# Two transformer blocks on one core: normalised tokens written once, low halves of the stacks moved to GpSimd, idle products on TensorE, and a new order table

## The edit

1. **Normalised tokens once.** `normalised_tokens` writes 192 channels once (two instructions in place of four). The second transpose of each token tile then fills 64 partitions. `split_high` becomes two copies (64x256 and 128x256), and DVE reads the high half of channels 128 to 191 from partitions 0 to 63 and writes the low half to 64 to 127.
2. **Low halves on POOL.** `stack_low` moves from DVE's list to POOL's, unchanged.
3. **Constant key rows later.** ACT copies `hot` after it has split slot 0's tokens.
4. **Last two slots on DVE.** Normalised tokens of the perceptron in slots 14 and 15 are written by DVE (`DVE_TAIL = 2`).
5. **Idle products.** `keep_clock` issues float32 products of a 128x128 tile of ones into a PSUM bank that nobody reads at that time: 28 before the first fold, 10 before slot 0's queries and keys, 20 before slot 1's transposes, 10 before slot 15's `mx`, 5 before its h0.
6. **Another table.** All ticks of `USES`, `WORK`, `ONCE` and of the setup are new, and `MOVES` shifts a stretch of single slots by a few ticks.

```diff
+DVE_TAIL = 2
...
-                        sb(f"rstd{k}", [128, 2]), sb(f"xn{k}", [128, 2, C + 64]), sb(f"XH{k}", [128, 2, NT], F32R),
+                        sb(f"rstd{k}", [128, 2]), sb(f"xn{k}", [128, 2, C]), sb(f"XH{k}", [128, 2, NT], F32R),
...
+        MOVES = {("prepare", 0): 1, ("attend", 15): -2, ("mlp", 2): 4, ("mlp", 14): 5, ("mlp", 1): 1,
+                 ("prepare", 1): -2, ("attend", 8): -1, ("mlp", 15): 2, ("prepare", 3): -1}
+
+        CLOCK = {"fold": 28, ("qk0", 0): 10, ("x", 1): 20, ("mx", SLOTS - 1): 10, ("h0", SLOTS - 1): 5}
...
+            group = "mlp" if name in MLP else "attend" if name in ATTEND else "prepare"
+            return table[layer(n)][name] + TICKS * n + MOVES.get((group, n), 0)
...
-                for dst, c0 in ((b.xn[:, t, 0:C], 0), (b.xn[:, t, C:C + 64], 128)):
-                    last = tensor_scalar(dst, X[:, 2 * i + t, c0:C], b.mv[:, t, 0:1], b.rstd[:, t:t + 1],
-                                         ALU.subtract, ALU.mult)
+                last = tensor_scalar(b.xn[:, t, :], X[:, 2 * i + t, :], b.mv[:, t, 0:1], b.rstd[:, t:t + 1],
+                                     ALU.subtract, ALU.mult)
...
-                v.tensor_tensor(b.XH[64:128, 1, 0:NT], bank[64:128, NT:2 * NT], b.XH[64:128, 1, 0:NT].bitcast(F32),
+                v.tensor_tensor(b.XH[64:128, 1, 0:NT], bank[0:64, NT:2 * NT], b.XH[0:64, 1, 0:NT].bitcast(F32),
...
-            def stack_low(n, t, keys):
-                dve.wait_ge(e.hi, hi_done(n, t, keys))
...
+            def stack_low(n, t, keys):
+                pool.wait_ge(e.hi, hi_done(n, t, keys))
...
-                copy(b.XH[:, :, 0:NT], bank.rearrange("p (r t) -> p r t", r=2)).then_inc(ev.xh, 1)
+                copy(b.XH[0:64, 1, 0:NT], bank[0:64, NT:2 * NT])
+                copy(b.XH[:, 0, 0:NT], bank[:, 0:NT]).then_inc(ev.xh, 1)
...
+            def perceptron_tokens(n):
+                if n >= SLOTS - DVE_TAIL:
+                    normalised_tokens(dve, v.tensor_scalar, m, NP, n)
...
+            def keep_clock(products):
+
+                for _ in range(products):
+                    mm(ps[:, S_BANK + 1, 0:128], ones[:], ones[:], start=True, stop=True)
+
+            pe.wait_ge(S.ones, 1)
+            keep_clock(CLOCK["fold"])
```

More of the change, by code:

```diff
@@ L1 @@
-from collections import namedtuple
+from collections import defaultdict, namedtuple
 from contextlib import ExitStack
@@ L85, in build @@
         ident = sb("ident", [128, 128])
+        ones = sb("ones", [128, 128])
         cos_t = sb("cos_t", [128, 2, HD])
@@ L176, in build @@
         ready_setup = sem("ready_setup")
[L179 removed]
+        S = events("setup", "cleared lnb fold_qkv fold_fc1 wq wf b_qk b_v b_fc1 scales bare bareT vkeys vvals hot ones")
         SCORES = -58
@@ L216, in tick @@
+        EARLY = ("stats", "inv_std", "xn", "xe")
         def tick(table, name, n):
[L217 to L226, removed]
+            group = "mlp" if name in MLP else "attend" if name in ATTEND else "prepare"
+            return table[layer(n)][name] + TICKS * n + MOVES.get((group, n), 0)
@@ new lines, in build @@
+        USE_AT, WORK_AT = defaultdict(list), defaultdict(list)
+        for name, at in ONCE.items():
+            USE_AT[at].append((name, 0))
+        for l in range(2):
+            for name in USES[l]:
+                for n in range(B * l, B * l + B):
+                    USE_AT[tick(USES, name, n)].append((name, n))
+            for name in WORK[l]:
+                for n in range(B * l, B * l + B):
+                    if n or name not in EARLY:
+                        WORK_AT[tick(WORK, name, n)].append((name, n))
@@ L238, in uses_due @@
         def uses_due(g):
-            once = [(u, 0) for u, s in ONCE.items() if s == g]
-            return [(u, due(l, g, s)) for l in range(2) for u, s in USES[l].items() if due(l, g, s) is not None] + once
+            return USE_AT.get(g, [])
         def work_due(g, names):
-            return [(w, due(l, g, WORK[l][w])) for l in range(2) for w in names
-                    if w in WORK[l] and due(l, g, WORK[l][w]) is not None
-                    and not (w in EARLY and due(l, g, WORK[l][w]) == 0)]
+            found = WORK_AT.get(g, [])
+            return [(w, n) for l in range(2) for name in names for w, n in found if w == name and layer(n) == l]
         ORDER = [use for g in range(FIRST, LAST + 1) for use in uses_due(g)]
@@ L816, in split_high, with window_rows @@
                     act.wait_ge(used, k * n)
-                copy(b.XH[:, :, 0:NT], bank.rearrange("p (r t) -> p r t", r=2)).then_inc(ev.xh, 1)
+                copy(b.XH[0:64, 1, 0:NT], bank[0:64, NT:2 * NT])
+                copy(b.XH[:, 0, 0:NT], bank[:, 0:NT]).then_inc(ev.xh, 1)
+            def window_rows():
+                act.wait_ge(hot_in, 16)
+                for p in range(2):
+                    copy(KM[p][64:128, :, :], hot[64:128, :].unsqueeze(1).broadcast_to([64, NH, NK]))\
+                        .then_inc(S.hot, 1)
             def stack_high(n, t, keys):
@@ L934, in _ @@
             act.dma_start(W2[:], layers[0].w2).then_inc(w2_in, 16)
-            act.wait_ge(hot_in, 16)
-            for p in range(2):
-                copy(KM[p][64:128, :, :], hot[64:128, :].unsqueeze(1).broadcast_to([64, NH, NK])).then_inc(S.hot, 1)
             for g in range(FIRST, LAST + 1):
@@ L998, in image_tokens @@
                     normalised_tokens(pool, g_.tensor_scalar, e, NA, n)
+            def stack_low(n, t, keys):
+                l = layer(n)
+                src, qs = (QKa, QS0) if l == 0 else (QK, QS)
+                pool.wait_ge(e.hi, hi_done(n, t, keys))
+                if keys:
+                    last = g_.tensor_tensor(KS[:, t, :, 32:48], heads(src[:, t, C:]), KS[:, t, :, 0:16].bitcast(F32),
+                                           ALU.subtract)
+                else:
+                    last = g_.tensor_tensor(qs[:, t, :, 16:32], heads(src[:, t, 0:C]), qs[:, t, :, 0:16].bitcast(F32),
+                                           ALU.subtract)
+                    if l == 1:
+                        last = g_.tensor_tensor(
+                            qs[:, t, :, 96:96 + 2 * WS].rearrange("p h (a j) -> p a h j", a=2),
+                            G[:, 2 * t:2 * t + 2, :, 0:WS],
+                            qs[:, t, :, 64:64 + 2 * WS].bitcast(F32).rearrange("p h (a j) -> p a h j", a=2),
+                            ALU.subtract)
+                    if l == 1 and t == 1:
+                        pool.wait_ge(e.qrel, n - B + 1)
+                        last = g_.tensor_tensor(qs[:, 1, :, 124:127], Mr, qs[:, 1, :, 92:95].bitcast(F32), ALU.subtract)
+                last.then_inc(e.lo, 1)
             def clear():
```

69 lines of the change are left out of this document (33 added, 36 removed), and 30 rows, old and new, of tables (USES, WORK).

## What the kernel has to compute

```python
h = layer_norm(x); qkv = h @ w_qkv + b_qkv            # per window
layer 0: q, k = rotary(q, rope), rotary(k, rope)
layer 1: attn += rel_h[..., :, None] + rel_w[..., None, :]   # from q and two tables
out = softmax(q * hd ** -0.5 @ k^T) @ v @ w_proj + b_proj
x = x + gamma_1 * out                                  # gamma in layer 0 alone
x = x + gamma_2 * (gelu(layer_norm(x) @ w_fc1 + b_fc1) @ w_fc2 + b_fc2)
...
```

## The kernel as it stood

| | |
|---|---|
| median of three runs | 606.36 us (604.7 to 607.12) |
| the profiled execution | 607.85 us, span of its instructions 606.1 us |
| PE busy | 520.5 us (86%), weight loads 463.8 us |
| DVE busy | 407.9 us (67%) |
| ACT busy | 363.4 us (60%) |
| POOL busy | 233.9 us (39%) |
| granted TensorE clock, mean | 0.924 of full speed |

### Profiler output for the unedited kernel

How to read it: one execution, slowest core, us unless ns; L and a number is a source line. 1 busy time by engine, 2 the same in 40 slices (tenths; PEclk the granted TensorE clock), 3 DMA queues, 4 the chain that set the end, 5 groups by cost and what they waited for, 6 DMA issues and landing times.

```text
span 606.1 us, 13291 instructions
## 1 busy us (share of the span) xinstructions
PE 520.5 (86%) x4686; PEld 463.8 (77%) x4686; DVE 407.9 (67%) x1002; ACT 363.4 (60%) x744; POOL 233.9 (39%) x300
## 2 busy tenths in 40 slices
PE   2446987799988989999999999999999998977845
PEld 1345876688987879898888889898989887866735
DVE  3587889678797585887777778787878684512020
ACT  0423346474554656587979696969696977644301
POOL 8025225443553553352718090808172404042130
PEclk9957779999798999999999999999999998979768
DMA  7310005000000000000000001000000000000000
GB/s 190 108 30 1 2 2 139 2 1 2 2 1 2 2 2 1 2 3 2 2 2 4 1 13 40 2 3 16 1 18 2 13 4 16 1 15 15 1 13 13
DMA packets 11055, 10.43 MB, mean 17 GB/s; under 512 B 3664, under 2 KB 9456, under 8 KB 10992
## 3 DMA queue, kind: packets, MB, share of 16 engines
q1 hardware_dynamic: 9264, 6.79, 4.2%
q10 hardware_dynamic: 1728, 2.81, 1.7%
HBM read 7.75 MB, written 1.57 MB: 15 GB/s over the span
## 4 chain that ended last, share of the span: by engine, by line
issue 44%; POOL 29%; PE 15%; DVE 6%; SPq 2%; ACT 2%; DMA 1%; POOLq 0%; ACTq 0%; DVEq 0%
POOL xna L333 11%; POOL xnm L333 7%; PE ps L1086 4%; POOL XB L984 3%; PE ps L1144 2%; POOL QKab L969 2%; POOL XB L993 2%; POOL rstdm L960 2%; PE ps L1289 1%; PE ps L1158 1%; SPq L376 1%; PE ps L1211 1%; POOL rstda L960 1%; DVE mneg L711 1%; DMA QS<-in_hot 1%
## 5 line engine op out<-in xcount | busy, mean ns | idle before, releaser
L711 DVE TENSOR_REDUCE mneg<-ps 98x2 f32<-98x392 f32 x192 | 107.4, 561 | 29.5 <-PE ps L1158 26.9
L873 ACT ACTIVATE PT<-ps 98x392 f32<-98x392 f32 x192 | 93.2, 492 | 55.6 <-PE ps L1211 53.5
L956 POOL TENSOR_SCALAR vepsm<-mvm 128x2 f32<-128x2 f32 x16 | 3.3, 209 | 256.1 <-DVE mvm L569 256.1
L1158 PE MATMUL ps<-KM,QT 128*98 128x196 f32 x384 | 78.0, 286 | 5.8 <-DVE mneg L711 3.6
L1211 PE MATMUL ps<-QT,KM 128*98 128x196 f32 x384 | 80.8, 296 | 0.0
L333 POOL TENSOR_SCALAR xna<-X,mva,rstda 128x192 f32<-128x192 f32 (+1 forms) x56 | 73.8, 1330 | 1.1
L1086 PE MATMUL ps<-WQ,XHa 128*128 128x384 f32 (+2 forms) x320 | 65.2, 311 | 10.0 <-DVE XHa L586 8.4
L1086 PE MATMUL ps<-XHm,WF 128*128 128x256 f32 x384 | 69.3, 299 | 3.4 <-DVE XHm L586 3.4
L1289 PE MATMUL ps<-W,GT 128*128 128x192 f32 x384 | 66.1, 329 | 5.0 <-ACT PET L903 2.2
L1289 PEld LDWEIGHTS ps<-W,GT 128*128 128x128 f32 x384 | 62.0, 190 | 7.2 <-ACT GT L915 4.5
L1158 PEld LDWEIGHTS ps<-KM,QT 128*98 128x98 f32 x384 | 53.9, 176 | 12.2 <-issue 3.9
(11 more groups left out here) (157 smaller groups left out, 1085.1 us busy)
## 6 DMA issues: line engine op xcount, KB each, us to landing
X<-in_x SPq DMA_DIRECT2D x8, 94.5 KB
out<-X SPq DMA_DIRECT2D x8, 94.5 KB
W<-in_w ACTq DMA_DIRECT2D x1, 576.0 KB, 6.1
W<-in_w SPq DMA_DIRECT2D x1, 576.0 KB, 3.8
raw<-in_w ACTq DMA_DIRECT2D x1, 384.0 KB, 3.5
raw<-in_w ACTq DMA_DIRECT2D x2, 192.0 KB, 4.6
raw<-in_w SPq DMA_DIRECT2D x1, 384.0 KB, 4.7
raw<-in_w SPq DMA_DIRECT2D x2, 192.0 KB, 5.0
```

Of the source, the lines that this page charges most:

```text
L711: v.tensor_reduce(mneg[n % 2][0:CH, 0:2 * NH].rearrange("p (t h) -> p t h", t=2)[:, :, h], bank[0:CH, 0:2 * NM].rearrange("p (t k) -> p t ...
L873: a.activation(PT[:, at % (2 * GROUP), :], ps[0:CH, ST_BANK + h % 2, 0:2 * NM], ACT.Exp)\
L1158: last = mm(ps[0:CH, S_BANK + h % 2, NM * t:NM * t + NM], QT[p][:, h, CH * t:CH * t + CH], KM[p][:, h, 0:NM], start=True, stop=True)
```

## Expected

Bounds: in-order queues, DVE's above all, up to 250 us, PE's own work to 504, then a chain of steps. Gains 4.4 + 1.0 + 3 + 4 + 6.7 = 19.1 from 607.85, less 1.5, gave 587 us; range 575 to 602.

## On the chip

Change in run time: -5.5%.

The changed kernel takes **573.06 us** (median of four runs, 570.78 to 575.75) against 606.38 us of the kernel before: a ratio of 0.945 (0.941 to 0.950). The profiled execution took 571.97 us with a span of 569.8.

A forecast was written before the change was run, and what follows sets the result against it.

The forecast's parts named there:

- Start: Slot 0's first projection: with the key rows copied behind ACT's split, PE starts at 20.93 instead of 25.31, 4.4 us earlier.
- The clock: Idle products raise PE's clock: 1.0 us gained in slot 0's projections and 1.2 us in slot 15's h.
- Low halves on POOL: Subtractions moved off DVE: 3 us gained in layer 0 (bounds 0 and 9.8), 0 in layer 1 (−14 to +6).
- the table: New ticks for every step: taken as 0 us, with 1 us per slot either way.
- Prices on POOL: POOL's two-input instructions: 0.59 to 0.74 us for 192 columns, 1.03 to 1.30 for 336.
- my marks of a wrong forecast: PE's stack transposes wait for POOL, the 28 products run past 13 us, or slots 8 to 11's period moves over 1 us.
- my mark of 1: Slots 8 to 11: the forecast is wrong if their period moves by more than 1 us.
- The rival of POOL held up by DVE: Layer 1: POOL's subtractions take 1.8 us each beside DVE, costing 35 us over eight slots; 622 us, chance 0.07.
- DVE 375 us busy: DVE's whole busy time: near 375 us, from 407.9 less eight times 1.42 and 2.6.
- Tokens at `mx`: PE's waits for the perceptron's tokens: 4 us gained at seven waits; all such waits fall from 18.6 to below 9 us.
- the end: Slots 13 to 15: 6.0 us from faster tokens, 1.2 from the clock, less 0.5; 6.7 us gained (bounds 3 to 10).
- the middle opens: Rival: with DVE relieved, eleven slots in the full and half-full stage each come 1 us earlier; 576 us, chance 0.13.

## Review

### Why the prediction was wrong, step by step

- **Start: right.** 4.4 us were forecast for slot 0's projection, 4.88 came (25.31 to 20.43). The 28 products were done at 10.51, the fold's 192-wide pairs took 0.59, and nothing waited for the key rows.
- **The clock: the step that failed.** The sum had 1.0 us at the start and 1.2 at the end, where idle products stand. The lower level had to be priced all along: its stretches lay among PE's waits all the way to 228 us and again from 508, and half of that time went. By the split 14.3 us were measured for the 2.2 (12.9 by the products' spacing, and some 4 of it may be the choice of the execution). The other terms of the sum, 19.1 − 2.2 = 16.9, are about what PE's waits fell by, 17.4. As each term went otherwise (below), a part of this agreement is luck; the kernel without table, low halves and idle products is the cleaner case: 4.4 + 4 + 6.0 = 14.4 us of waits forecast, 15.6 measured, and 16.4 of clock on top. Which waits bring back the clock I can't say: the kernel after without idle products has 21.0 us less of waits and 8.4 less of clock.
- **Low halves on POOL, and the table: two terms that can't be priced apart.** 3 + 0 us were forecast, 5.5 measured for the pair; but the low halves cost 10.8 under the old table, outside the 0 to 9.8 us gained that I had as bounds in layer 0. I had looked at what is queued behind POOL's new waits and named the attention bias and the perceptron's norm; the next slot's tokens, which PE waits for, I left out. The table's 0 us failed for the same reason, and its 1 us per slot either way just about covers what was measured (14.7 us lost, 16.3 gained): its worth is in that order.
- **Prices on POOL: right for 192 columns, below the forecast for 336.** The subtractions of 128x192 took 0.62 to 0.67 us on average, those of 128x336 0.87 where 1.03 to 1.30 stood. Of my marks of a wrong forecast one was met, though by little: stack transposes did wait for POOL, 5.3 us in slots 0 to 2, and their weight loads 3.6 us in layer 1. In layer 1 the last low half came at most 0.6 us ahead of the transposes; the period of slots 8 to 11 rose from 31.3 to 32.2 us, by 0.9, just inside my mark of 1. The rival of POOL held up by DVE didn't come; the reverse did, in the kernel with tokens written twice.
- **DVE 375 us busy: wrong,** 386.6. I took 0.354 us for each subtraction that leaves, 32 us in all; the low halves alone take 18.7 us of DVE (405.3 busy with them there, under the new table). In DVE's row of the kernel before such instructions start 0.27 apart and overlap:

```profile
36.11 0.35 DVE L641 TENSOR_TENSOR KS<-QKab,KS 128x192 fp32r<-128x192 f32 x1
36.38 0.34 DVE L632 TENSOR_TENSOR VE<-ps,b_qkv 60x192 f32<-60x192 f32 x1
36.65 0.34 DVE L644 TENSOR_TENSOR QS<-QKab,QS 128x192 fp32r<-128x192 f32 x1
```

- **Tokens at `mx`, and the end.** The waits fell further than to 9 us, to 4.2. From slot 12's mx to the end the lead over the kernel before grew from 25.5 to 36.3 us, 10.8 where I had 6.7 and 10 as the upper bound. Behind 504 us the lower level added 10.8 us before and 4.8 after, 6.0 less where I had 1.2; that is the excess. DVE's two token writes took 1.20 us in slots 14 and 15 where I had 0.74. By slot 4's mx the lead was already 26.2 us. What the single writes gave slots 1 to 7 through `xna` had no term, though POOL had spent 37.8 us on their second writes. The chain that ended last, on the page of before, names `xna` first; no run here takes it alone, so its share is open.

```profile
POOL xna L333 11%; POOL xnm L333 7%; PE ps L1086 4%; POOL XB L984 3%; PE ps L1144 2%; POOL QKab L969 2%; POOL XB L993 2%; POOL rstdm L960 2%; PE ps L1289 1%; PE ps L1158 1%; SPq L376 1%; PE ps L1211 1%; POOL rstda L960 1%; DVE mneg L711 1%; DMA QS<-in_hot 1%
```

Of the rivals, "the middle opens" (576 us) came nearest in time, by another way: the full middle lost 3.5 us of PE's work, and the gain came ahead of 250 us.

### What to carry to other kernels

Split PE's time by the granted clock before summing a forecast: a removed wait can bring back time at the upper level as well, so that it is worth more than its own length. Here the whole was 1.4 and 2.05 times the waits in two kernels without idle products, but there is no fixed factor: one kernel had the clock back with no less of waits. When a step moves to another engine's list, look for what is queued behind its new wait, and price the move and the order together: a move alone or an order alone may each lose where the two together gain. Undo parts of a change in pairs before believing what a single one shows, and profile more than one execution before splitting a span by the clock.

### What the runs showed of the hardware

- The granted clock can fall where PE is busy most of the time: in the kernel after it went from 1.0 to 0.5 at 44.8 us behind gaps of 0.92, 0.92 and 0.50 us in PE's row, and at 61.9 in the fold of the perceptron's bias, whose products have one column each.
- The same program gets a different share of the upper level from one execution to the next, and its time goes with it: 604.9 to 606.1 us of span at 0.924, 599.8 to 603.6 at 0.935 and more.
- A DVE product with both operands in SBUF stands still while POOL works in an unbroken row on operands of its own: 3.46 us for 0.52. The Trainium skill, SBUF — State Buffer, section Who interferes with whom, states this exclusion for a DVE instruction with two SBUF inputs beside a GpSimd one that reads SBUF; the rows agree. They show more than one instruction's length: DVE's ended 0.4 us behind the last of five of POOL's that stood without a gap between them.
